# A recommendation tower on one core: the last macro's pairs made by TensorE, and early one-hot units placed among the first macro's products

### Which function is being tuned?

```python
e = jnp.stack([tbl_0[ids[:, 0]], ..., tbl_26[ids[:, 26]]], axis=1)   # (2048, 27, 128)
dot = jnp.einsum('bnd,bmd->bnm', e, e)
z = dot.reshape(2048, 27 * 27)[:, tri_indices(27)]                    # 351 pairs
h = jnp.concatenate([z, dense_ctx], axis=1)                          # (2048, 367)
h = jnp.maximum(h @ W_top1 + b_top1, 0.0)                            # 512
h = jnp.maximum(h @ W_top2 + b_top2, 0.0)                            # 256
y = h @ W_top3                                                       # (2048, 1)
```

### What was edited?

The 13 loads of the last macro's pairs are gone, and so is its way through `gram`. In their place, seven steps T have TensorE turn the products in groups of four blocks (64 samples on partitions), ScalarE and VectorE copy the parts of a pair's row to `z`, and three steps P turn `z` to pairs, with the high and low split straight from PSUM, a chunk at a time; the first hidden product waits for each chunk by itself. Pairs are taken as (a, a - c) and not (a, a + c). Besides, the five early units of the second macro stand among the first macro's products and its empty H and G steps, not in the prologue; Z stands three steps earlier in `BODY`; the weights' loads use three buffers, the first three waiting only for the tables to be split; and a table's load waits until the third one before it has landed. The core of the diff:

```diff
@@ -77,13 +77,13 @@
+
+
     EARLY = 5
-    PRO = ["U", "U", "R", "E", "U", "R", "U", "E", "R", "U", "R", "U", "E", "U", "R", "U", "E", "R", "U", "R", "E", "R", "U", "R"]
-
-
-    BODY = [("H", 0), ("D", 0, 0, 0), ("H", 1), ("C",), ("D", 0, 0, 1), ("H", 2), ("D", 0, 1, 0), ("H", 3), ("D", 0, 1, 1), ("D", 1, 0, 0),
-            ("G", 0), ("D", 1, 0, 1), ("G", 1), ("D", 1, 1, 0), ("S",), ("D", 1, 1, 1),
-            "U", "R", "U", "R", "U", "R", "U", "R", "U", "R", "U", "U", "R", "U", "R", "U", ("Z",), "R", "U", "R"]
+    PRO = ["U", "R", "U", "R", "U", "R", "U", "U", "R", "R", "U", "R", "U", "U", "R", "U", "R", "U", "R"]
+    BODY = [("H", 0), ("D", 0, 0, 0), ("H", 1), "E", ("C",), ("D", 0, 0, 1), ("H", 2), "E", ("D", 0, 1, 0), ("H", 3), "E", ("D", 0, 1, 1),
+            ("D", 1, 0, 0), ("G", 0), "E", ("D", 1, 0, 1), ("G", 1), "E", ("D", 1, 1, 0), ("S",), ("D", 1, 1, 1),
+            "U", "R", "U", "R", "U", "R", "U", "R", "U", "R", "U", "U", "R", ("Z",), "U", "R", "U", "R", "U", "R"]
     def steps_of(order, m):
...
@@ -97,7 +97,8 @@
                     steps.append(("U", m + 1, u))
                 u += 1
             elif x == "E":
-                steps.append(("U", m + 2, e))
+                if m == 0:
+                    steps.append(("U", m + 1, e))
                 e += 1
             elif x == "R":
                 steps.append(("R", m + 1) + RB[r])
...
@@ -111,7 +112,9 @@
     STEPS = steps_of(PRO, -1)
     for mm in range(NM + 1):
         STEPS += steps_of([x for x in BODY if mm < NM or x[0] in "HGS"], mm)
-    STEPS = [x for x in STEPS if x != ("C", NM - 1)]
+    at = STEPS.index(("Z", NM - 1))
+    STEPS[at:at + 1] = [("T", n) for n in range((NF + 3) // 4)] + [("P", c) for c in range(len(ZC))]
+    STEPS = [x for x in STEPS if x not in (("C", 0), ("C", NM - 1))]
     USE = {x: n for n, x in enumerate(x for x in STEPS if x[0] in "UR")}
...
+        stage = sb("stage", [P, 2, 2 * H2], fp32)
...
+
+        z = emb[0:G, 0, :, :].rearrange("p n d -> p (n d)")[:, 0:S * KZ].rearrange("p (s k) -> p s k", s=S)
-        part = work[:, H2_AT:H2_AT + 2 * H2]
-        W_PARTS = [(part[0:w, 0:H1], w1_hi[0:w, c, :], w1_lo[0:w, c, :], w_top1[c * P:c * P + w, :]) for c, (_, w) in enumerate(ZC)]
-        W_PARTS += [(part, w2_hi[:, c:c + 2, :].rearrange("p c h -> p (c h)"), w2_lo[:, c:c + 2, :].rearrange("p c h -> p (c h)"),
+        parts = [work[:, H2_AT:H2_AT + 2 * H2], stage[:, 0, :], stage[:, 1, :]]
+        W_PARTS = [(parts[c][0:w, 0:H1], w1_hi[0:w, c, :], w1_lo[0:w, c, :], w_top1[c * P:c * P + w, :]) for c, (_, w) in enumerate(ZC)]
+        W_PARTS += [(parts[c // 2], w2_hi[:, c:c + 2, :].rearrange("p c h -> p (c h)"), w2_lo[:, c:c + 2, :].rearrange("p c h -> p (c h)"),
...
+        pair_ps = [dot_ps[0], dot_ps[1], turned[3]]
+
+        PAIR_ROWS = [min(P, 1 + NPAIR - c) for c, _ in ZC]
+
+        def turned_dots_out(engine, copy, n):
+            engine.wait_ge(turn_full, n + 1)
+            for q, b in enumerate(range(4 * n, min(4 * n + 4, NF))):
+                src = turned[n % 4][0:G, q * P:(q + 1) * P].rearrange("g (s a) -> g s a", s=S)
+                direct = min(NC, NF - 1 - b)
+
+                if direct:
+                    last = copy(z[:, :, b + 2:b + 2 + 28 * (direct - 1) + 1:28], src[:, :, b + 1:b + 1 + direct])
+                if direct < NC:
+                    k, a = b - 53 + 28 * (direct + 1), b + direct + 1 - NF
+                    last = copy(z[:, :, k:k + 28 * (NC - direct - 1) + 1:28], src[:, :, a:a + NC - direct])
+            last.then_inc(turn_out[n % 2], 1)
...
@@ -269,6 +295,8 @@
             def load_table(n):
                 wait(sp, lo_done, n - NRAW + 1)
+                if n >= 3:
+                    sp.wait_ge(raw_in[(n - 3) % NRAW], 32 * ((n - 3) // NRAW + 1))
                 src = tables[ON_PE[n]].rearrange("(p k) d -> p (k d)", k=KTS[n])
                 for p0, p1 in ((0, RP // 16 * 16), (RP // 16 * 16, RP)):
                     sp.dma_start(raw[n % NRAW][p0:p1, 0:KTS[n] * D], src[p0:p1, :]).then_inc(raw_in[n % NRAW], 16)
...
@@ -290,52 +318,54 @@
             def load_weights(n):
-                if n == 0:
+                if n < 3:
                     sp.wait_ge(lo_done, NO)
                 else:
-                    sp.wait_ge(w_lo_done, n)
+                    sp.wait_ge(w_lo_done, n - 2)
                 dst, _, _, src = W_PARTS[n]
                 if len(src.shape) == 3:
                     dst = dst.rearrange("p (c h) -> p c h", c=2)
-                sp.dma_start(dst, src).then_inc(w_raw_in, 16)
+                sp.dma_start(dst, src).then_inc(w_raw_in[n], 16)
...
+            def dense(m):
+
+                sp.wait_ge(ones_done, 1)
+                wait(sp, z_lo_out, m)
+                c, p = DENSE_AT
+                sp.dma_start(zt[p:p + ND, c, :], dense_t[:, MACRO * m:MACRO * (m + 1)]).then_inc(zt_in, 16)
+
+            def pairs(m):
+                dense(m)
+
+                sp.wait_ge(gram_in, 32 * (m + 1))
+                load_pieces(sp, m, PIECES)
             def send(m):
                 sp.wait_ge(h_out, (H2C + 1) * (m + 1))
                 sp.dma_start(out.rearrange("(m r) o -> m o r", m=NM)[m], y[:, :]).then_inc(y_sent, 16)
-            load_weights(0)
+            for n in range(3):
+                load_weights(n)
             for m in range(NM - 1):
                 products(m)
-                pairs(m, 0, len(PIECES))
+                pairs(m)
                 if m > 0:
                     send(m - 1)
                 for n in range(EARLY if m == 0 else 0, NO):
-                    if m == 0 and 1 <= n - EARLY < NW:
-                        load_weights(n - EARLY)
+                    if m == 0 and 3 <= n - EARLY + 2 < NW:
+                        load_weights(n - EARLY + 2)
                     ids_upto(UNIT[m + 1, n] + NIDS)
-
-            products(NM - 1)
-            pairs(NM - 1, 0, 8)
+            dense(NM - 1)
             send(NM - 2)
             send(NM - 1)
...
@@ -409,6 +439,29 @@
                 if half == 1:
                     last.then_inc(dot_full, 1)
+            def turn_dots(n):
+                if n == 0:
+
+                    for q in range(NQ):
+                        pe.wait_ge(dot_out[q], T * NM)
+                    pe.wait_ge(turned_out, len(USE))
+                if n >= 4:
+
+                    pe.wait_ge(turn_out[n % 2], (n - 4) // 2 + 1)
+                for q, b in enumerate(range(4 * n, min(4 * n + 4, NF))):
+                    last = nc.tensor.transpose(turned[n % 4][0:G, q * P:(q + 1) * P], dots[:, b, :], ident[:, :])
+                last.then_inc(turn_full, 1)
+
+            def turn_pairs(n):
+                c, w = ZC[n][0], PAIR_ROWS[n]
+                if n == 0:
+
+                    pe.wait_ge(turn_out[0], 4)
+                    pe.wait_ge(turn_out[1], 3)
+                for s in range(S):
+                    last = nc.tensor.transpose(pair_ps[n][0:w, s * G:(s + 1) * G], z[:, s, c:c + w], ident[0:G, 0:G])
+                last.then_inc(pairs_full, 1)
+
             def product(bank, w_hi, w_lo, x_hi, x_lo, first, final):
                 nc.tensor.matmul(bank, w_hi, x_hi, start=first, stop=False)
                 nc.tensor.matmul(bank, w_hi, x_lo, start=False, stop=False)
...
                 for c, (_, w) in enumerate(ZC):
+                    if m == NM - 1 and n == 0:
+
+                        pe.wait_ge(z_lo_out, NM + c + 1)
...
@@ -509,14 +565,23 @@
                     nc.scalar.copy(*dots_of(t, q)).then_inc(dot_out[1], 1)
             def pairs_high(m):
-                if m == NM - 1:
-
-                    act.wait_ge(gram_in, 32 * NM)
-                    act.wait_ge(z_lo_out, m)
-                    load_pieces(act, m, PIECES[8:])
                 act.wait_ge(zt_in, 16 * NZT * (m + 1))
                 nc.scalar.copy(z_hi[:, :, :], zt).then_inc(z_hi_out, 1)
+
+            def turn_out_odd(n):
+                if n % 2 == 1:
+                    turned_dots_out(act, nc.scalar.copy, n)
+
+            def last_high(n):
+                if n == 0:
+
+                    act.wait_ge(zt_in, 16 * (NZT * (NM - 1) + 1))
+                    c, p = DENSE_AT
+                    nc.scalar.copy(z_hi[p:p + ND, c, :], zt[p:p + ND, c, :]).then_inc(z_hi_out, 1)
+                w = PAIR_ROWS[n]
+                act.wait_ge(pairs_full, n + 1)
+                nc.scalar.copy(z_hi[0:w, n, :], pair_ps[n][0:w, 0:MACRO]).then_inc(z_hi_out, 1)
             def hidden1_high(m, n):
                 bank, count = hidden(("H", m, n))
...
@@ -596,6 +661,25 @@
                                         z_hi[:, :, :].rearrange("p c n -> p (c n)").bitcast(fp32), ALU.subtract
                                         ).then_inc(z_lo_out, 1)
+            def turn_out_even(n):
+                if n == 0:
+
+                    dve.wait_ge(dot_full, T * NQ * NM)
+                    nc.vector.memset(z[:, :, 0:1], 1.0)
+                if n % 2 == 0:
```

(36 more changed lines are left out.)

### What did one profiled run look like?

The page is one execution under the profiler, slowest core; times in us unless marked ns, Lnnn a source line. Parts: engine busy times, 40 slices in busy tenths (PEclk is TensorE's granted clock), DMA queues, the critical chain, the costliest instruction groups (busy, mean ns, idle before and its releaser), DMA issues.

```text
span 414.2 us, 14235 instructions
## 1 busy us (share of the span) xinstructions
PE 336.2 (81%) x6192; PEld 314.1 (76%) x6192; DVE 253.5 (61%) x733; ACT 184.4 (45%) x248; POOL 266.9 (64%) x279
## 2 busy tenths in 40 slices
PE   0848876775499968999799979998999699999336
PEld 0748875665488967899689968997899688998235
DVE  4699996136446677295739585769465864752011
ACT  2245463424425651375227542665256524672112
POOL 6777777778777777777777777777777777000000
PEclk9987988695699999999899989999999989999859
DMA  7886762445325475266515662556255733300310
GB/s 174 207 216 175 182 136 81 146 131 146 94 60 180 98 111 117 65 195 116 129 54 195 114 137 60 187 108 139 72 180 99 139 88 118 110 23 5 129 37 0
DMA packets 37385, 49.24 MB, mean 119 GB/s; under 512 B 18530, under 2 KB 29306, under 8 KB 37324
## 3 DMA queue, kind: packets, MB, share of 16 engines
q1 hardware_dynamic: 27356, 30.33, 23.7%
q0 software_dynamic: 8704, 17.84, 21.8%
q10 hardware_dynamic: 1264, 0.17, 0.2%
HBM read 37.82 MB, written 10.49 MB: 117 GB/s over the span
## 4 chain that ended last, share of the span: by engine, by line
PE 49%; DVE 20%; DMA 15%; SPq 8%; issue 5%; ACT 3%
DVE onehot L580 16%; PE dot_ps L407 13%; PE h_ps L413 8%; PE turned L380 7%; PE turned L382 7%; DMA gram<-work 6%; SPq L250 6%; PE h_ps L414 5%; PE h_ps L415 5%; DMA idsb<-in_ids_t_dram 3%; DMA work<-in_W_top_dram 2%; PE turned L392 2%; DMA work<-in_tbl_dram 2%; DVE tab_lo L558 2%; PE h_ps L453 2%
## 5 line engine op out<-in xcount | busy, mean ns | idle before, releaser
L361 POOL DMA_INDIRECT emb<-in_tbl_dram,ids_sb x272 | 266.2, 979 | 84.2 <-issue 81.4
L580 DVE TENSOR_SCALAR onehot<-idsb,rowid 125x256 fp32r<-125x256 int32 x656 | 203.7, 385 | 53.3 <-DMA idsb<-in_ids_t_dram 32.4
L380 PE MATMUL turned<-onehot,tab_hi 125*128 125x256 f32 x656 | 175.3, 303 | 26.2 <-DVE onehot L580 11.7
L382 PE MATMUL turned<-onehot,tab_lo 125*128 125x256 f32 x656 | 167.8, 290 | 0.0
L380 PEld LDWEIGHTS turned<-onehot,tab_hi 125*128 125x128 f32 x656 | 130.2, 199 | 30.5 <-issue 18.1
L382 PEld LDWEIGHTS turned<-onehot,tab_lo 125*128 125x128 f32 x656 | 130.8, 199 | 0.0
L496 ACT COPY emb_t<-turned 128x512 f32<-128x512 f32 x64 | 80.7, 1271 | 0.3 <-PE turned L392 0.2
L488 ACT COPY emb_t<-turned 128x256 f32<-128x256 f32 x75 | 52.0, 693 | 51.9 <-PE turned L382 51.9
L407 PE MATMUL dot_ps<-emb_t 128*27 128x27 f32 x4096 | 58.0, 198 | 9.9 <-issue 8.8
L407 PEld LDWEIGHTS dot_ps<-emb_t 128*27 128x27 f32 x4096 | 48.5, 110 | 21.3 <-issue 12.0
L413 PE MATMUL h_ps<-z_hi,w_hi 128*128 128x256 f32 (+1 forms) x96 | 33.7, 351 | 30.5 <-DVE z_lo L595 24.8
(11 more groups left out here) (32 smaller groups left out, 173.9 us busy)
## 6 DMA issues: line engine op xcount, KB each, us to landing
idsb<-in_ids_t_dram SPq DMA_DIRECT2D x80, 125.0 KB
gram<-work SPq DMA_DIRECT2D x8, 864.0 KB
emb<-in_tbl_dram,ids_sb POOLq DMA_INDIRECT x272
gram<-work SPq DMA_DIRECT2D x8, 416.0 KB
work<-in_tbl_dram SPq DMA_DIRECT2D x6, 448.0 KB
work<-gram SPq DMA_DIRECT2D x83, 27.0 KB
before_weights<-in_tbl_dram SPq DMA_DIRECT2D x3, 448.0 KB
work<-in_W_top_dram SPq DMA_DIRECT2D x4, 256.0 KB, 3.6
```

The lines of the kernel that those rows point to most:

```text
L361: nc.gpsimd.indirect_dma_start(out=emb[:, tile, n, :], out_offset=None, in_=tables[f], in_offset=bass.IndirectOffsetOnAxis(ap=ids_sb[:, T ...
L380: nc.tensor.matmul(bank[:, 0:MACRO], tab_hi[0:RP, CHUNK0[n] + k, :], onehot[0:RP, c % RING, :], start=(k == 0), stop=False)
L382: nc.tensor.matmul(bank[:, 0:MACRO], tab_lo[0:RP, CHUNK0[n] + k, :], onehot[0:RP, c % RING, :], start=False, stop=(k == KTS[n] - 1)).then_ ...
L580: nc.vector.tensor_scalar(onehot[0:RP, c % RING, :], idsb[0:RP, u % NIDS, :], rowid[KTS[n]][0:RP, k:k + 1], None, ALU.is_equal).then_inc(o ...
```

### How long did it take before?

| what | value |
|---|---|
| time, median of 3 runs | 418.15 us (417.13 to 418.52) |
| time of the profiled execution | 416.21 us |
| its span in the profile | 414.2 us |
| TensorE (PE) matmul, busy | 336.2 us (81%) |
| VectorE (DVE), busy | 253.5 us (61%), of it one-hot columns 203.7 us (x656, mean 385 ns) |
| ScalarE (ACT), busy | 184.4 us (45%) |
| GpSimd (POOL), busy | 266.9 us (64%), of it 272 gathers 266.2 us (mean 979 ns) |

### What was predicted before the run?

The prediction took VectorE to limit the head and GpSimd's gathers to cap the last rows' gain at 17 us. It summed 418.15 - 15 (head and stretch) - 6 (end) = 397 us, with slippage 398, range 391 to 408.

### Faster or slower?

Run time went down by 5.5%.

| | before | after |
|---|---|---|
| time, median of 4 runs | 417.64 us (414.44 to 418.52) | 394.03 us (391.68 to 395.98) |
| ratio, 95% interval | | 0.9446 (0.9369 to 0.9522) |
| time of the profiled execution | 416.21 us | 393.05 us |
| its span in the profile | 414.2 us | 391.2 us |

The account below looks back on a forecast made before the run.

Parts of the forecast that it names:

- The early units free VectorE, and the head gains about 13 us: Head: 40 columns out of the prologue free about 12.7 us; first products near 53 us, first hidden product about 13 us earlier.
- no longer come late one by one: Head: with three buffers the weights stop arriving late singly; the first hidden product waits for gathers and pairs, near 95 us.
- The waits for z_lo (11.7 us in the steady stretch) should shrink with Z earlier: Steady stretch: TensorE's waits for z_lo outside the end, 11.7 of 24.8 us, should shrink with Z moved earlier.
- head and stretch together: Start to the last turned rows: joint gain taken as 15 us, under the 17 us maximum.
- The gathers cap what can come forward: Steady stretch: GpSimd runs without a stop, last gather ending at 351.9 us; last rows, turned at 371.2, gain 17 at most.
- the bound of 17: Last turned rows: 19.3 us behind the last gather, less some 2 us for landing, so 17 us forward at most.
- The end gains 6 us: End: 11.7 us from products' store to first hidden product become 7, thus 5 gained, plus 1 from TensorE's clock.
- The strongest way to a slower time: Moved Z finds pairs not landed, ScalarE stands, TensorE lacks free banks, small copies cost the store's time: 421 us; slower 0.04.

### Why was the prediction right in the time and wrong in the way?

The kernel went from 417.6 to 394.0 us, ratio 0.9446 (0.9369 to 0.9522). The main cause is the place of the step that splits the pairs in high and low (Z), as the hidden layers wait for the low part (`z_lo`), which VectorE makes. Set three steps earlier in the list, alone, it took the kernel before to 0.9732 (0.9661 to 0.9804) of its time, some 12 us: TensorE's five waits for the low part, 11.7 us in all, were gone, and its clock no longer fell behind them. The second cause is the end: the products' turn by TensorE in place of the store and the 13 loads saved 6.7 us, and a clock that stays at full 1.9 us more, by the traces. With that part alone the kernel took 407.1 us beside 419.7 (the runs gave no interval; the profiled spans differ by 8.9 us).

Point by point:

- **The early units free VectorE, and the head gains about 13 us: wrong.** The prediction took five units out of the prologue, had the weights early by three buffers, and let the first hidden product wait only for rows and pairs, there near 95 us. The first step held in the main: the first products start at 55.7 us in place of 64.8, 9.2 us earlier where 12 were forecast. The next failed, that the weights, in three buffers, "no longer come late one by one". The last two of five weights' loads still stand in the queue of SyncE behind the pairs' loads and six loads of ids; the first of them is sent at 91.6 us and lands 12.3 us later, and the first hidden product starts at 108.5 us for 109.5. I had looked at the buffers of the weights and not at what stands ahead of their loads in the queue. Of 13 us, 1.0 came. Nor would early loads have been enough: when all five were sent by 54.1 us, TensorE waited 2.8 us for a gather of the second macro until 97.9 us, and the last split of the weights, which stands in the list behind that macro's last units, ended at 104.4 us; the first hidden product came at 104.5. With the early units and the prologue put back as before, and the rest of the change kept, the kernel took 392.7 us, ratio 0.9343 (0.9259 to 0.9427), which can't be told from the full change: the move of the early units is worth nothing here.
- **The waits for z_lo (11.7 us in the steady stretch) should shrink with Z earlier: right, and undersized in the sum.** I counted head and stretch together as 15 us; with the 13 us of the head taken as they stand, 2 are left for the stretch. The stretch alone gave 13.3 us: 9.9 of idle time and 3.4 of busy time at a clock that no longer fell. Its mechanism I had not seen: VectorE takes its list in order, and behind a late load of ids it had 26 one-hot columns to make before each of the five low parts, which came 3.8 us after the high part at one Z (286.3 us for 282.5). TensorE began the hidden layer 0.1 us after the low part. The Trainium skill, "Perfetto Trace Analysis", section "Tensor Engine Instruction (MATMUL, LD_WEIGHTS)", says that ScalarE, VectorE and GpSimd are strictly first in, first out; the trace agrees, as the low part starts at the end of the 26 columns (285.3 us) and not at the end of its input.
- **The gathers cap what can come forward: right, and it kept the sum small.** The prediction let the last turned rows come forward by 17 us at most, as GpSimd goes on without a stop. GpSimd's last gather ends at 351.9 us before and at 352.6 us after. When the changed kernel with all weights sent early brought the first hidden product forward by 4.0 us, TensorE waited 4.3 us for gathers, and the time stayed at 393.96 us; with the early units put back it came 6.7 us earlier, and 7.8 us went to such waits (392.7 us). In both the last rows were turned no earlier (357.6 and 358.8 us for 356.8). So the head and the stretch could not both have paid: by these two runs, most of the head's 13 us would have been waited away, had they come. In the full change itself the cap did not bind: TensorE waited for no gather in the steady stretch. The forecast's 15 us come from the bound of 17 and not from the sum of the two parts, 13 and up to 11.7. That 14.3 us came, but as 1.0 from the head and 13.3 from the stretch, is luck.
- **The end gains 6 us: right in kind, low in size.** 8.6 us came. I took 7 us from the products' store to the first hidden product, and it was 5.4 from the end of their copy, where before it was 12.1: the 39 small copies follow each other faster than I had costed them (below). The last stretch, by the clock, gave 1.9 us and not 1: the 64 matmuls behind it were busy 8.8 us for 10.6.
- **The strongest way to a slower time, ScalarE standing at the earlier Z for pairs that have not landed: it did not happen.** In the seven macros that still load their pairs, ScalarE waited for them once, 3.9 us at the first.

Thus a head overrated by 12 us, a stretch underrated by 11 (counted as the 2 that the head leaves of the 15) and an end underrated by 3 gave 394 where 398 was forecast. The first two errors cancel by chance. The time by itself would have confirmed the wrong account; only the cut by stretches tells.

### What carries over to other kernels?

A wait for an operation that is short by itself (z_lo, 0.95 us) can be the queue of the engine that does it: look at what stands ahead of it in that engine's list, and move it up in that list before anything else. Then look at what the backlog holds up next (here the low part of the hidden layer, for which TensorE waited 2.5 us in all). A gain at the head counts only if every stream that must keep up with it is ahead too; compare the end of the steadiest stream (here the gathers, 43.1 to 43.5 us for a macro) with the end of the last work that uses it. And a load that is to come earlier must come earlier in its queue, not only have a buffer of its own, and so must the work that is done on it in the list of its engine.

### What did the runs show of the hardware that was not expected?

- **A short wait costs more than itself.** Behind four of the five waits for z_lo, each 2.0 to 2.5 us, TensorE's clock fell to the lower of its two levels (1.2 of 2.4 GHz) for a time: the granted clock was 0.70 of full from 201.0 to 205.0 us, 0.63 from 242.5 to 246.5, 0.53 from 288.0 to 291.5 and 0.67 from 331.1 to 334.5; behind the first wait, from 156.1 us, it stayed at 1.00. In the changed kernel, without the waits, it was at full from 113 us, some 5 us into the stretch, to its end (both kernels start the stretch at half, behind the wait for the weights), and the same matmuls of the steady stretch were busy 240.7 us in place of 244.1. In the kernel with all weights sent early, whose only long wait in the stretch is one of 2.3 us for a gather, ended at 313.2 us, the clock was at 0.50 from 314 to 316 us. The Trainium skill, "TensorE: Matmul & The Clock Gate", part 1, says that the throttled clock is the default and activity releases it; the trace agrees in the direction, as the falls follow the waits (0.86 in the 14.3 us behind the long wait of the end, 1.00 once it was gone).
- **Small copies overlap.** In the end of the changed kernel, VectorE's copies of 64 partitions and 4 to 52 elements out of PSUM have a duration of 150 to 220 ns each, but start about 0.1 us after each other. Its timeline (start us, us, engine, line, operation):

```profile
376.07 0.21 DVE L259 COPY emb<-turned 64x36 f32<-64x36 f32 x1
376.17 0.17 DVE L262 COPY emb<-turned 64x16 f32<-64x16 f32 x1
376.25 0.20 DVE L259 COPY emb<-turned 64x32 f32<-64x32 f32 x1
376.35 0.18 DVE L262 COPY emb<-turned 64x20 f32<-64x20 f32 x1
```

  Two engines did the 39 copies in the 3.1 us from 374.1 to 377.2 us, among TensorE's turns.
- **A load can take far longer behind others.** The fourth weights' load, 256 KB, landed 12.3 us after its issue behind six loads of ids of 125 KB each and among the gathers; in the kernel before, where one load of ids went just ahead, it was 5.0 us for the second and 2.6 to 2.7 us for the next two.
